# Depooling places from step functions on GpSimd and one TensorE sum; the first expert's scaled tokens on ScalarE

## The edit

The places are found without marks and scans. The first small product is joined by a second, of 154 columns, over a triangular matrix times the lengths (two new VectorE operations, `trilens`), so that every patch has all patch ends beside its own. GpSimd finds from them which ends count (`same`, `valid`, with one reduction by VectorE, `times`) and writes for each patch a step over the 512 tokens; one product with ones per sequence sums the steps, and one VectorE operation per sequence compares the sums with the place. VectorE's marks, clamps and scans are gone. The semaphore that TensorE awaits ahead of the second half of the QKV products (`len_ready`) now follows `trilens`, which stands behind the cast of the ones in VectorE's program.

For the first expert, ScalarE writes the scaled tokens in 8 parts; GpSimd starts with the second expert, and only after the first round's comparisons. UNITS moves three of VectorE's products for the experts forward, one of them into the second round.

```diff
...
-UNITS = ((0, 0, 0), (0, 0, 0), (0, 1, 1), (1, 2, 2), (1, 2, 2), (1, 2, 2), (1, 2, 2), (1, 2, 2))
+UNITS = ((0, 0, 0), (0, 0, 1), (0, 2, 2), (1, 2, 2), (1, 2, 2), (1, 2, 2), (1, 2, 2), (1, 2, 2))
 UNITS_SEEN = [sum(sum(u) for u in UNITS[:r]) + UNITS[r][0] for r in range(len(UNITS))] + [sum(sum(u) for u in UNITS)]
...
     put("eps", np.full((P, 1), EPS))
     put("eps2", np.full((P, 1), EPS * EPS))
-    put("iota_p", p[:, None])
+    put("place", p[:, None] + 1)
     put("bd16", (p[:, None] // DH8 == np.arange(H16)[None]) / (2 * math.pi))
...
         lens_i = sb("lens_i", [SC, B], I32)
         lens_f = sb("lens_f", [SC, B])
-        bidx = sb("bidx", [SC, 2, B])
-        bhit = tmp[0:SC, 0:TB, :].rearrange("p t d -> p (t d)").bitcast(BF16).rearrange("p (b n) -> p b n", b=B)
         ones_bf = sb("ones_bf", [SC, SC], BF16)
-        bcum = [tmp[0:SC, TB * (1 - b):TB * (2 - b), :].rearrange("p t d -> p (t d)") for b in range(B)]
         onehot = sb("onehot", [SC, B, S])
+        nb = B + B * SC
+        trilens = onehot[:, 0, 0:B * SC].rearrange("p (b n) -> p b n", b=B)
+        ends = onehot[:, 0, 160:160 + nb]
+        wraps = onehot[:, 0, 320:320 + nb]
+        same = trilens
+        valid, begin, times = (onehot[:, 0, 480 + 4 * k:480 + 4 * k + B] for k in range(3))
+        step = onehot[:, 1, :].bitcast(BF16).rearrange("p (b n) -> p b n", b=B)
         csum = sb("csum", [SC, B])
...
                     pe.wait_ge(loaded["const_b"], 16)
                     pe.wait_ge(s["len_ready"], 1)
-                    pe.matmul(bank[1][0:SC, 0:B], lhsT=cst("tri", SC)[:, 0:SC], rhs=lens_f[:, :], start=True, stop=True).then_inc(s["cs_psum"], 1)
+                    pe.matmul(bank[1][0:SC, 0:B], lhsT=cst("tri", SC)[:, 0:SC], rhs=lens_f[:, :], start=True, stop=True)
+                    pe.matmul(bank[1][0:SC, B:nb], lhsT=cst("ones", SC)[:, 0:SC], rhs=trilens, start=True, stop=True).then_inc(s["cs_psum"], 1)
                 if t >= 4:
...
                                      rhs=wqkv1[:, 2 * D:3 * D], start=True, stop=True)
                 last.then_inc(s["v1_psum"], 1)
+            pe.wait_ge(s["step_ready"], 2)
+            for b in range(B):
+                pe.matmul(bank[b][0:SC, :], lhsT=ones_bf[:, :], rhs=step[:, b, :], start=True, stop=True).then_inc(s["cum_psum"], 1)
             pe.wait_ge(s["vpad_ready"], 4)
             pe.wait_ge(s["upd_ready"], 1)
-            pe.matmul(bank[1][0:SC, 0:B * D], lhsT=cst("lmat", SC), rhs=upd[:, :, :], start=True, stop=True).then_inc(s["dep_psum"], 1)
+            pe.matmul(bank[2][0:SC, 0:B * D], lhsT=cst("lmat", SC), rhs=upd[:, :, :], start=True, stop=True).then_inc(s["dep_psum"], 1)
             pe.wait_ge(s["dep_ready"], 1)
-            for b in range(B):
-                pe.wait_ge(s["hit_ready"], b + 1)
-                pe.matmul(bank[b][0:SC, :], lhsT=ones_bf[:, :], rhs=bhit[:, b, :], start=True, stop=True).then_inc(s["cnt_psum"], 1)
-            pe.wait_ge(s["cnt_read"], 2)
+            pe.wait_ge(s["onehot_ready"], 2)
...
-            pe.wait_ge(s["wing_ready"], 1)
-            pe.wait_ge(s["onehot_ready"], 2)
             pe.wait_ge(loaded["bin"], 16)
...
             def turn_ys(e, b):
-                pe.wait_ge(s["ys_ready"], e + 1)
+                if e == 0:
+                    pe.wait_ge(s["ys0_ready"], b + 1)
+                else:
+                    pe.wait_ge(s["ys_ready"], e)
                 if e or b:
...
                 copy(ysT[:, e % 2, b * S:(b + 1) * S], bank[0]).then_inc(s["ysT_ready"], 1)
+            act.wait_ge(s["s_ready"], 1)
+            for b in range(B):
+                for t in range(TB * b, TB * b + TB):
+                    last = act.activation(ys[:, 0, t, :], y[:, t, :], ACT.Identity, scale=sc8[:, t, 0:1])
+                last.then_inc(s["ys0_ready"], 1)
             for b in range(B):
                 copy_ysT(0, b)
+            act.activation(smx[:, 0:1], cst("eps"), ACT.Silu)
             for g in range(4 * NE):
...
                                k_sc.unsqueeze(3).to_broadcast([P, NT, H16, DH8]), ALU.mult).then_inc(s["vext_ready"], 1)
+            pool.wait_ge(s["ends_ready"], 1)
+            link(pool.tensor_scalar(wraps, ends, 0.0, float(S), ALU.is_le, ALU.mult))
+            link(pool.tensor_tensor(ends, ends, wraps, ALU.add))
+            pool.tensor_scalar(valid, ends[:, 0:B], 1.0, None, ALU.is_ge)
+            pool.tensor_scalar(begin, ends[:, 0:B], -1.0, None, ALU.add)
+            for b in range(B):
+                last = pool.tensor_scalar(same[:, b, :], ends[:, B + SC * b:B + SC * (b + 1)], ends[:, b:b + 1], None, ALU.is_equal)
+            link(last)
+            pool.tensor_tensor(same, same, cst("tri", SC)[:, 0:SC].unsqueeze(1).to_broadcast([SC, B, SC]),
+                               ALU.mult).then_inc(s["same_ready"], 1)
+
             for t in range(NT):
                 pool.wait_ge(s["nmx_ready"], t + 1)
                 pool.tensor_tensor(lx[:, t % 3, :, :], lx[:, t % 3, :, :], nmx[:, t % 3, :].unsqueeze(2).to_broadcast([P, HX, SC]),
                                    ALU.add).then_inc(s["lx_ready"], 1)
+
+            pool.wait_ge(loaded["wqkv1"], 112)
+            pool.wait_ge(s["times_ready"], 1)
+            pool.wait_ge(s["sg_ready"], 1)
+            link(pool.tensor_scalar(times, times, 1.0, None, ALU.is_equal))
+            link(pool.tensor_tensor(valid, valid, times, ALU.mult))
+            for b in range(B):
+                pool.tensor_scalar(step[:, b, :], cst("iota_l", SC), begin[:, b:b + 1], valid[:, b:b + 1], ALU.is_ge,
+                                   ALU.mult).then_inc(s["step_ready"], 1)
...
                                    ALU.subtract).then_inc(s["shifted_pool"], 1)
             pool.wait_ge(s["s_ready"], 1)
-            for e in range(NE):
+            pool.wait_ge(s["ge_ready"], 2)
+            for e in range(1, NE):
                 if e >= 2:
...
                 if t == 0:
                     dve.wait_ge(loaded["lens"], 32)
-                    dve.tensor_copy(lens_f[:, :], lens_i[:, :]).then_inc(s["len_ready"], 1)
+                    link(dve.tensor_copy(lens_f[:, :], lens_i[:, :]))
                     dve.wait_ge(loaded["const_a"], 16)
...
                     dve.wait_ge(loaded["const_b"], 16)
                     dve.tensor_copy(ones_bf[:, :], cst("ones", SC)[:, 0:SC])
+                    for b in range(B):
+                        last = dve.tensor_scalar(trilens[:, b, :], cst("tri", SC)[:, 0:SC], lens_f[:, b:b + 1], None, ALU.mult)
+                    last.then_inc(s["len_ready"], 1)
                 elif t == 6:
                     dve.wait_ge(s["cs_psum"], 1)
-                    dve.tensor_scalar(bidx[:, 0, :], bank[1][0:SC, 0:B], -1.0, None, ALU.add)
-                    dve.tensor_scalar(bidx[:, 1, :], bank[1][0:SC, 0:B], S - 1.0, None, ALU.add)
+                    dve.tensor_copy(ends, bank[1][0:SC, 0:nb]).then_inc(s["ends_ready"], 1)
...
             x_out(NT - 3)
+            dve.wait_ge(s["same_ready"], 1)
+            dve.tensor_reduce(times, same, AX.X, ALU.add).then_inc(s["times_ready"], 1)
             dve.wait_ge(s["clip_exp"], 1)
...
                 last = dve.tensor_tensor(upd[:, b, :], upd[:, b, :], ginit[:, :], ALU.mult)
             last.then_inc(s["upd_ready"], 1)
+            for b in range(B):
+                dve.wait_ge(s["cum_psum"], B)
+                dve.scalar_tensor_tensor(onehot[:, b, :], bank[b][0:SC, :], 1.0, cst("place", SC).to_broadcast([SC, S]), ALU.max,
+                                         ALU.is_equal).then_inc(s["onehot_ready"], 1)
             dve.wait_ge(s["dep_psum"], 1)
-            dve.tensor_copy(depool[:, :, :], bank[1][0:SC, 0:B * D].rearrange("p (b d) -> p b d", b=B)).then_inc(s["dep_ready"], 1)
-            dve.tensor_scalar(win[:, :], win[:, :], gres[:, 0:1], None, ALU.mult).then_inc(s["wing_ready"], 1)
-            for b in range(B):
-                link(dve.tensor_scalar(onehot[:, b, :], cst("iota_l", SC), bidx[:, 0, b:b + 1], None, ALU.is_equal))
-                dve.scalar_tensor_tensor(bhit[:, b, :], cst("iota_l", SC), bidx[:, 1, b:b + 1], onehot[:, b, :], ALU.is_equal,
-                                         ALU.add).then_inc(s["hit_ready"], 1)
-            for b in range(B):
-                dve.wait_ge(s["cnt_psum"], b + 1)
-                dve.tensor_scalar(onehot[:, b, :], bank[b][0:SC, :], 1.0, None, ALU.min).then_inc(s["cnt_read"], 1)
-            for b in range(B):
-                dve.wait_ge(s["cnt_read"], b + 1)
-                link(dve.tensor_tensor_scan(bcum[b], onehot[:, b, :], onehot[:, b, :], 0.0, ALU.add, ALU.max))
-                link(dve.tensor_scalar(bcum[b], bcum[b], -1.0, 0.0, ALU.add, ALU.max))
-                link(dve.tensor_scalar(bcum[b], bcum[b], SC - 1.0, None, ALU.min))
-                dve.tensor_scalar(onehot[:, b, :], bcum[b], cst("iota_p", SC), None, ALU.is_equal).then_inc(s["onehot_ready"], 1)
```

(14 more changed lines are left out.)

## What the kernel has to compute

```python
def _hnet_depool(h, h_patch_full, patch_lens):
    ...
    bidx = jnp.cumsum(patch_lens, axis=1) - 1
    boundary_mask = jnp.zeros((bsz, seqlen), dtype=jnp.int32)
    boundary_mask = boundary_mask.at[jnp.arange(bsz)[:, None], bidx].set(1)
    ...
    depool = s.reshape(bsz, plen, D_MODEL)
    plug = jnp.clip(jnp.cumsum(boundary_mask, axis=1) - 1, 0, plen - 1)
    depool_out = depool[jnp.arange(bsz)[:, None], plug]
    return depool_out + h

def _L1_ffn_ref(x, wg, w1, w3, w2):
    ...
    scores = jax.nn.softmax(xt @ wg, axis=-1)
    top_scores, sel = jax.lax.top_k(scores.T, CAPACITY)
    token_idx = sel.reshape(-1)
    routed = xt[token_idx] * top_scores.reshape(-1, 1)
    routed = routed.reshape(NUM_EXPERTS, CAPACITY, dim)
    h = jax.nn.silu(jnp.einsum('ecd,edh->ech', routed, w1)) * jnp.einsum('ecd,edh->ech', routed, w3)
    routed_out = jnp.einsum('ech,ehd->ecd', h, w2).reshape(-1, dim)
    out = jnp.zeros_like(xt).at[token_idx].add(routed_out)
    return out.reshape(bz, slen, dim)

x = x + _L0_attn_ref(_layernorm(x, axis=-1), ...)
x = x + _L0_xattn_ref(ctx_2048, _layernorm(x, axis=-1), ...)
x = x + _L0_ffn_ref(_layernorm(x, axis=-1), ...)
x = x + _L1_attn_ref(_layernorm(x, axis=-1), ...)
x = x + _L1_xattn_ref(_layernorm(x, axis=-1), ctx_2048, mask_BxS2_if0, ...)
x = x + _L1_ffn_ref(_layernorm(x, axis=-1), ...)
```

## Where the time went without the edit

| | before |
|---|---|
| time, median of 3 (lowest to highest), us | 414.86 (414.23 to 415.05) |
| the profiled execution's own time, us | 413.84 |
| its span, us | 412.0 |
| mean granted TensorE clock | 0.892 |
| busy, us: TensorE matmul, VectorE, ScalarE, GpSimd | 337.7, 318.2, 205.7, 116.5 |
| share of the chain that ended last: TensorE, VectorE, ScalarE, DMA, GpSimd | 62%, 22%, 7%, 4%, 1% |

### One profiled run, no edit

How to read it: one execution, slowest core, us unless ns; L and a number is a source line. 1 busy time by engine, 2 the same in 40 slices (tenths; PEclk the granted TensorE clock), 3 DMA queues, 4 the chain that set the end, 5 groups by cost and what they waited for, 6 DMA issues and landing times.

```text
span 412.0 us, 6684 instructions
## 1 busy us (share of the span) xinstructions
PE 337.7 (82%) x2332; PEld 212.0 (51%) x2333; DVE 318.2 (77%) x883; ACT 205.7 (50%) x371; POOL 116.5 (28%) x85
## 2 busy tenths in 40 slices
PE   8979875872523825999999999999749899999996
PEld 4423453651202403666766766665534445555996
DVE  5898886797589788899999999978861865655664
ACT  4777535653440513787887877882224234443000
POOL 5600002330000113657676665650043121100000
PEclk9999999997555765899999999997557999999999
DMA  8200000000000288960000000000000000000001
GB/s 255 65 1 2 0 2 0 2 0 2 0 0 0 64 162 159 199 184 2 2 2 2 2 0 2 2 3 0 2 0 0 0 2 1 0 0 2 2 2 51
DMA packets 10935, 12.11 MB, mean 29 GB/s; under 512 B 1580, under 2 KB 9751, under 8 KB 10519
## 3 DMA queue, kind: packets, MB, share of 16 engines
q1 hardware_dynamic: 10247, 10.68, 10.6%
q0 software_dynamic: 224, 0.79, 1.1%
q10 hardware_dynamic: 432, 0.23, 0.3%
HBM read 9.59 MB, written 2.10 MB: 28 GB/s over the span
## 4 chain that ended last, share of the span: by engine, by line
PE 62%; DVE 22%; ACT 7%; DMA 4%; issue 3%; POOL 1%; SPq 0%; DVEq 0%; ACTq 0%; POOLq 0%
PE psum L641 14%; PE psum L737 14%; PE psum L750 7%; PE psum L656 7%; PE psum L631 4%; DVE y L1101 2%; DMA big<-qk_parts 2%; PE psum L404 2%; PE psum L719 2%; PE psum L415 2%; PE psum L434 2%; DVE stats L1084 2%; ACT big L969 1%; PE psum L361 1%; DMA qk_parts<-arena 1%
## 5 line engine op out<-in xcount | busy, mean ns | idle before, releaser
L1062 POOL TENSOR_SCALAR ring<-ring,tmax 128x512 f32<-128x512 f32 x48 | 74.8, 1566 | 52.1 <-DVE tmax L1377 52.1
L1377 DVE CUSTOM_DVE_ANT_0 ring<-psum,const 128x512 f32<-128x512 f32 x128 | 80.6, 686 | 5.4 <-PE psum L631 5.4
L969 ACT ACTIVATE big<-psum 128x512 f32<-128x512 f32 x128 | 69.2, 594 | 16.2 <-PE psum L641 14.9
L641 PE MATMUL psum<-const,ring 128*128 128x128 f32 x512 | 68.1, 284 | 0.0
L641 PEld LDWEIGHTS psum<-const,ring 128*128 128x128 f32 x512 | 56.7, 144 | 14.8 <-issue 10.4
L737 PE MATMUL psum<-big,arena 128*128 128x512 f32 x128 | 60.1, 609 | 0.3 <-DVE big L1448 0.3
L1011 ACT ACTIVATE sg<-psum 128x512 f32<-128x512 f32 x32 | 19.1, 597 | 40.8 <-PE psum L737 39.7
L737 PEld LDWEIGHTS psum<-big,arena 128*128 128x128 f32 x128 | 23.4, 195 | 22.5 <-issue 22.3
L802 ACT ACTIVATE big<-psum 128x512 f32<-128x512 f32 (+3 forms) x34 | 21.7, 642 | 24.5 <-PE psum L570 8.7
L1068 POOL TENSOR_TENSOR big<-y,sc 128x1024 f32<-128x1024 f32 x8 | 16.2, 2030 | 62.3 <-PE psum L719 34.5
L961 ACT ACTIVATE ring<-ring,tmax 128x512 f32<-128x512 f32 x32 | 23.1, 723 | 17.7 <-DVE tmax L1377 17.7
(11 more groups left out here) (240 smaller groups left out, 546.2 us busy)
## 6 DMA issues: line engine op xcount, KB each, us to landing
arena<-in_w SPq DMA_DIRECT2D x2, 1024.0 KB, 14.4
qk_parts<-arena SPq DMA_DIRECT2D x12, 128.0 KB, 5.6
big<-qk_parts SPq DMA_DIRECT2D x6, 192.0 KB
big<-qk_parts SPq DMA_DIRECT2D x6, 128.0 KB
x<-in_x SPq DMA_DIRECT2D x2, 256.0 KB, 3.7
out_x<-x SPq DMA_DIRECT2D x2, 256.0 KB, 2.3
const<-in_const SPq DMA_DIRECT2D x1, 486.5 KB
wqkv<-in_wqkv SPq DMA_DIRECT2D x2, 192.0 KB, 4.3
```

The costliest lines, as they stand in the source:

```text
L641: last = pe.transpose(bank[4 + i % 3][:, k * P:(k + 1) * P], tw[:, i % 8, k * P:(k + 1) * P], ident)
L969: act.activation(pT[:, pair % 2, i % 2, :, (j // 2) * P:(j // 2 + 1) * P], bank[4 + i % 3].rearrange("p (k n) -> p k n", k=4), ACT.Exp, sc ...
L1062: pool.tensor_scalar(tw[:, i % 8, :], tw[:, i % 8, :], tmax[:, i % 8:i % 8 + 1], None, ALU.subtract).then_inc(s["shifted_pool"], 1)
L1377: dve.tensor_tensor_reduce(out=tw[:, i % 8, :], in0=bank[i % 4], in1=cst("dist")[:, at:at + S], scale=1.0, scalar=-3.0e38, op0=ALU.mult, o ...
```

## A guess before measuring

The prediction took everything behind the delayed QKV products as serial, and the scores as waiting for the DMA of the heads. Its sum was 414.86 + 2.1 - 1.7 = 415.3 us, range 413.3 to 417.2 us.

## On the chip

Change in run time: +0.5%.

| | before | after |
|---|---|---|
| time, median (lowest to highest), us | 414.06 (411.49 to 416.95), 20 runs | 416.27 (413.79 to 419.13), 20 runs |
| ratio to before, 95% interval | | 1.005 (1.0029 to 1.0072) |
| the profiled execution's own time, us | 413.84 | 418.55 |
| its span, us | 412.0 | 416.7 |
| mean granted TensorE clock | 0.892 | 0.881 |

The change makes the kernel slower by 0.5%, 2.2 us at the median. Single executions of one kernel lie up to 5.5 us apart, and the two profiled ones are 4.7 us apart, so the traces show where time goes, and the medians how much it is.

A forecast was written before the change was run, and what follows sets the result against it.

The forecast's parts named there:

- At the attention's start: Start of the scores: VectorE's new chain ends earlier, but the scores still wait for the heads' DMA; no change.
- At the beginning: Second half of the QKV products: the later signal and the 154-column product delay it, and everything behind is serial; plus 2.1 us.
- At the router: First two comparisons: without GpSimd's scaled tokens beside them, the count and the turns behind come earlier; minus 1.7 us.
- The product moved into the second round: Router rounds: the expert product that UNITS moves into the second round was counted as nothing.
- The rival that was named: Two operations slip in quickly, moved product fills TensorE's idle time between counts: about 413.6 us; chance of faster 0.27.

The follow-up runs named there:

- the router's part alone: Kernel before with only the first expert's tokens scaled on ScalarE, GpSimd from the second expert and behind the first comparisons, and the new UNITS: 412.31 us, ratio 0.9937.
- the kernel with the cast freed: Changed kernel with VectorE awaiting its converted lengths only ahead of the triangular operations, not ahead of the identity's cast: 415.44 us, ratio 1.0022.

## Afterwards

### Why the direction was right and the terms too small

The main cause of the slower time is one wait in the first 23 us. The change moves the signal that TensorE awaits in the middle of the first QKV products behind several VectorE operations. The start alone (the two new operations, the later signal and the second product), put into the kernel before, made it slower by 1.03% (0.72 to 1.34%), 4.3 us, while the router's part alone made it faster by 0.63% (0.39 to 0.87%), 2.6 us. The two add up to 0.40%, within the interval of the measured 0.5% (0.29 to 0.72%). With the lengths' products behind the last QKV product and the cast of the identity freed from its new wait, everything else of the change kept, the kernel took 411.5 us, a ratio of 0.9941: the loss is gone, and the router's gain stays. From 1.005 to 0.9941 is 4.5 us, about what the start alone had cost.

**At the attention's start the forecast was no change, because the scores wait for the DMA of the heads and not for VectorE. Right.** VectorE finished the places 10.3 us ahead of the scores, and they were still released by that DMA (10.73 us of idle time put down to it, 6.13 before). From the first mark to the last comparison with the place VectorE needed 9.0 us before (148.40 to 157.39 us) and 1.28 us now; at this point that bought nothing.

**At the beginning the forecast was 2.1 us: the signal waits for the cast of the ones and two small operations, and a product of 154 columns comes on top, so that the QKV products go on at 14.9 to 15.6 us. The wait was named rightly; the term was mis-sized.** It was about 4.3 us at the median (3.0 to 5.6 us), and 5.9 us in the traced execution (feature products from 22.6 instead of 16.7 us). Two things were left out.

- The cast of the identity, which stands ahead of the ones. The forecast took the line of VectorE up to the ones as unchanged. But the change also makes VectorE wait for its own conversion of the lengths before it goes on. The next cast was so issued at 12.96 instead of 12.81 us, and GpSimd's second product of the cross-attention's keys had begun at 12.86 us (12.83 us before). GpSimd's two products run to 14.08 us; the cast took 1.66 instead of 0.21 us, and the reductions behind it started at 14.08 instead of 12.95 us. Of the eight traced kernels, the four that have the new wait start this cast 0.10 us after GpSimd's second product and show 1.66 us for it; the four without the wait start it 0.02 us before that product and show 0.21 us. In each of the four with the wait the next reduction starts within 0.01 us of the end of that product. With that wait alone taken out of the changed kernel the QKV products went on at 15.16 us, inside the 14.9 to 15.6 us of the forecast. So the wait is shown to cause the long cast; that it is GpSimd's product that holds it is read from the times, as moving that product was not tried. The Trainium skill, page "SBUF — State Buffer", section "SBUF: two separate sides", says that VectorE, in a two-port mode or with two inputs in SBUF, and GpSimd take one shared pair of ports under an exclusive lock, which whoever starts first keeps for the whole instruction; the trace agrees, 0.21 against 1.66 us for one and the same cast, though no run here shows in which mode the cast ran.
- The clock. TensorE was idle for 2.70 us, and the granted clock behind it was 0.50, 1.2 GHz, from 16 to 22 us: the second half of the QKV products took 5.33 instead of 2.83 us, 2.5 us more. With the wait filled with other products they took 2.75 us. How much of the median this makes is not settled: with the wait filled the kernel took 415.66 us (ratio 1.0019, 0.9993 to 1.0044), which can't be told from the changed kernel's 1.005. In the traced execution of the start alone the clock stayed up there; 2.6 of its 4.9 us lay at the start and the rest in later stretches of lower clock.

**At the router the forecast was a gain of 1.7 us, because the comparisons no longer run beside GpSimd's scaled tokens. Right in mechanism and in size for that step:** the first comparisons took 1.29 instead of 3.01 us, and the first hidden products followed them after 4.48 instead of 6.19 us, 1.71 us less. ScalarE's 2.45 us of scaling ran beside the comparisons without lengthening them. By the same section of the Trainium skill, comparisons with two inputs in SBUF and GpSimd's products meet on that lock, and ScalarE never waits on it; the trace agrees, 3.01 us beside GpSimd against 1.29 us beside ScalarE.

**The product moved into the second round was counted as nothing. That was probably too little, by about 0.9 us.** From the start of the hidden products to that of the down products the trace shows 68.5 us in the changed kernel and 69.4 us before; the six traced kernels with the moved product show 67.7 to 68.8 us, the two without it 69.4 and 71.6 us. The move was not run by itself, and the rest of the router's part was in all six. The router's part as a whole gave 2.6 us, which 1.7 + 0.9 would make, but its interval of 1.6 to 3.6 us holds 1.7 alone as well.

The rival that was named, that the two operations slip in quickly and the moved product fills TensorE's idle time, so that the time falls to 413.6 us, did not come. The two operations did take only 0.41 us, but they came late; the moved product may have given its part. That the time of 416.27 us lay only 1 us above the 415.3 us forecast, and inside its range, is partly luck. The two misses had opposite signs: where the forecast had 2.1 - 1.7, a change of 0.4 us, the parts tried alone gave 4.3 - 2.6, and the whole 2.2 us. And the forecast was added to 414.86 us, while the kernel before now took 414.06 us. With 4.3 in place of 2.1 us the forecast's own sum would be 417.5 us, above its range.

### What to carry to other kernels

When a signal is moved behind more work of an engine, follow that engine's whole queue up to the new place, not only the operations that were added: here a new wait of 0.15 us let a cast of 0.21 us run into another engine's instruction and cost 1.1 us. Time taken from an engine that isn't what a stage waits for is worth nothing there, while a small product laid into the middle of the densest stretch of TensorE can cost more than all of it saves; laid at the end of that stretch, and with the cast freed, it cost nothing measurable. Where single executions differ by 5 us, read causes from the starts of the stages in the traces and sizes from medians of parts tried alone.

### What the hardware showed that was not expected

An idle time of TensorE at the same place did not always bring the clock down: behind 2.70 us in the changed kernel the granted clock was 0.50, behind 2.44 us in the kernel with the start alone the products ran at the full rate (2.75 us), and behind 2.01 us in the kernel with the cast freed it fell again in part (4.34 us). The length of the gap alone doesn't decide it.

The conversion of the lengths, 2 columns, takes 1.20 us in the kernel before and 0.93 to 1.20 us in all eight traced kernels, and it ends in each within 0.03 us of the end of GpSimd's first product. By these times GpSimd already held VectorE there before the change, and TensorE waited 0.20 us for it; no run moved that product.
